# A decoder layer's prelude: items by tile of a batch, five split buffers, earlier stack loads

## The diff under test

The 16 items go by batch, by tile, by chunk, and query before key. The split has five buffers instead of three, and the parts' buffers move to another region. Group 0's stacks are loaded behind four items; those of groups 1 and 2 are loaded behind item 9's store, once the first batch's eight items are stored. The values blocks go behind items 3, 5, 11 and 13, and 32 units (eight runs of four) are interleaved from item 10 on. The load of x (`rows`) moves from the end of the prelude to ScalarE's attention, behind its loop.

```diff
--- before.py
+++ after.py
@@ -55,7 +55,7 @@
 LATER_KEY = -1e30
 RING = 3
 UNIT_STEP = 400
-ITEMS = 3
+ITEMS = 5
 QUERY_PARTS = (0, 0, 0, 1, 1, 2)
 KEY_PARTS = (0, 1, 2, 0, 1, 0)
 STACK = len(QUERY_PARTS) * HD
@@ -128,6 +128,14 @@
     def output_at(self, s, lag):
 
         return [(back, c) for back in (1, 0) for c in range(CPB) if self.last[c] + lag == s + self.ns * back]
+
+
+
+ORDER = [(n + CPB * b, m) for b in range(B) for tile in range(KD) for n in range(CPB) for m in (tile, KD + tile)]
+LAST_ITEM = len(ORDER) - 1
+VALUES_BEHIND = {3: 0, 5: 1, 11: 2, 13: 3}
+UNITS_BEHIND = {10: 0, 11: 1, 12: 3, 13: 4, 14: 6, 15: 7}
+UNITS_BEHIND_VALUES = {2: 2, 3: 5}
 
 
 
@@ -213,7 +221,7 @@
         v_all = feat_b[:].rearrange("p k t -> p (k t)").rearrange("p (n t r) -> p n t r", n=NN, t=QT)
         whole = carve(region_m, "m", [ITEMS, CH])
         rest = carve(region_m, "m", [ITEMS, CH])
-        parts = carve(region_m, "m", [ITEMS, 3, CH], BF16)
+        parts = carve(region_r, "rp", [ITEMS, 3, CH], BF16)
         ctxT_s = carve(region_m, "m", [KD, B * SKV])
         ntop_r = carve(region_m, "m", [P])
         wo_s = carve(region_w, "w", [KD, D])
@@ -360,7 +368,7 @@
         ROUNDS = (TILES - 5) // 6
         assert 6 * ROUNDS + 5 == TILES
 
-        EARLY_UNITS = [range(3 * e, 3 * e + 3) for e in range(6)]
+        EARLY_UNITS = [range(4 * e, 4 * e + 4) for e in range(8)]
 
         @block.sync
         def _(sync):
@@ -424,16 +432,17 @@
                     zero_slots(n)
 
 
-            for n in range(NCH):
-                for m in range(4):
-                    store_parts(4 * n + m, n, m, (q_parts_d, k_parts_d)[m // KD], m % KD)
-                if n == CPB - 1:
-                    wait_stored(4 * CPB)
+            for it, (n, m) in enumerate(ORDER):
+                store_parts(it, n, m, (q_parts_d, k_parts_d)[m // KD], m % KD)
+                if it == 3:
+                    wait_stored(4)
                     sync.wait_ge(set_up, 5)
                     load_stacks(ss, 0, 0)
-            load_stacks(ss, 1, 1)
+                if it == 9:
+                    wait_stored(8)
+                    load_stacks(ss, 1, 1)
+                    load_stacks(ss, 2, 2)
             wait_stored(N_ITEMS)
-            load_stacks(ss, 2, 2)
             sync.wait_ge(v_ready, 2 * NCH)
             attention(SELF, ss)
 
@@ -643,13 +652,8 @@
                 act.wait_ge(rest_ready, it + 1)
                 act.activation(parts[:, it % ITEMS, 1, :], rest[:, it % ITEMS, :], ACT.Copy).then_inc(part2_ready, 1)
 
-            for n in range(NCH):
+            def take_values(n):
                 b, c = divmod(n, CPB)
-                part1(4 * n)
-                for it in range(4 * n + 1, 4 * n + 4):
-                    part1(it)
-                    part2(it - 1)
-                part2(4 * n + 3)
                 for v in range(2):
                     act.wait_ge(v_ready, 2 * n + v + 1)
                     for u in range(2):
@@ -657,9 +661,13 @@
                                              PS[:, 4 + v, u * D:(u + 1) * D].rearrange("p (g r) -> p g r", g=NG), ACT.Copy)
                     ins.then_inc(v_taken, 1)
 
-            act.wait_ge(v_ready, 2 * NCH)
-            act.wait_ge(ctx_step, 8)
-            act.dma_start(rows[:], x.rearrange("b (t p) d -> p (b t) d", p=P)).then_inc(rows_in, 16)
+            part1(0)
+            for it in range(1, N_ITEMS):
+                part1(it)
+                part2(it - 1)
+                if it - 1 in VALUES_BEHIND:
+                    take_values(VALUES_BEHIND[it - 1])
+            part2(LAST_ITEM)
 
             def attention(A, s, probs):
                 def exponentials(n):
@@ -674,6 +682,7 @@
                 with act.Fori(0, LOOPS) as i:
                     for p in range(RING):
                         exponentials(RING * i + p)
+                act.dma_start(rows[:], x.rearrange("b (t p) d -> p (b t) d", p=P)).then_inc(rows_in, 16)
                 exponentials(NN - 2)
                 exponentials(NN - 1)
 
@@ -931,24 +940,17 @@
 
             pe.wait_ge(wqkv_in, 16)
             pe.wait_ge(gate_out, 4)
-            for n in range(NCH):
-                last = n == NCH - 1
-                if n == CPB:
-                    project_keys()
-                if last:
-                    first_units(range(0))
+            def project_item(it):
+                n, m = ORDER[it]
                 pe.wait_ge(xT_in[n], 16)
-                for m in range(4):
-                    if n:
-                        pe.wait_ge(whole_ready, 4 * (n - 1) + m + 1)
-                    for k in range(KD):
-                        mm = pe.matmul(PS[:, m, :], wqkv_s[:, k, m * P:(m + 1) * P], feat_a[:, k, n * CH:(n + 1) * CH],
-                                       start=(k == 0), stop=(k == KD - 1))
-                    mm.then_inc(projected, 1)
-                    if last:
-                        first_units(EARLY_UNITS[m])
-                if n == CPB:
-                    project_values()
+                if it >= 4:
+                    pe.wait_ge(whole_ready, it - 3)
+                for k in range(KD):
+                    mm = pe.matmul(PS[:, it % 4, :], wqkv_s[:, k, m * P:(m + 1) * P], feat_a[:, k, n * CH:(n + 1) * CH],
+                                   start=(k == 0), stop=(k == KD - 1))
+                mm.then_inc(projected, 1)
+
+            def project_self_values(n):
                 if n:
                     pe.wait_ge(v_taken, 2 * n)
                 for v in range(2):
@@ -958,8 +960,22 @@
                             mm = pe.matmul(PS[:, 4 + v, u * D:(u + 1) * D], feat_a[:, k, t0:t0 + P], wqkv_s[:, k, 2 * D:3 * D],
                                            start=(k == 0), stop=(k == KD - 1))
                     mm.then_inc(v_ready, 1)
-                    if last:
-                        first_units(EARLY_UNITS[4 + v])
+
+            for it in range(N_ITEMS):
+                if it == 8:
+                    project_keys()
+                if it == 10:
+                    project_values()
+                project_item(it)
+                if it in UNITS_BEHIND:
+                    if it == 10:
+                        first_units(range(0))
+                    first_units(EARLY_UNITS[UNITS_BEHIND[it]])
+                if it in VALUES_BEHIND:
+                    n = VALUES_BEHIND[it]
+                    project_self_values(n)
+                    if n in UNITS_BEHIND_VALUES:
+                        first_units(EARLY_UNITS[UNITS_BEHIND_VALUES[n]])
             first_units(range(EARLY_UNITS[-1].stop, SELF.nu))
 
 
@@ -1241,13 +1257,18 @@
                     v.tensor_tensor(xv_all[0:SKV, NG * b:NG * (b + 1), :], PS[0:SKV, 6, b * D:(b + 1) * D].rearrange("p (g r) -> p g r", g=NG),
                                     bv_b[0:SKV].rearrange("p (g r) -> p g r", g=NG), ALU.add).then_inc(ctx_step, 1)
 
-            def take_whole(it, make):
+            def take_whole(it):
                 r = it % ITEMS
+                n, m = ORDER[it]
                 v.wait_ge(projected, it + 1)
                 if it >= ITEMS:
                     v.wait_ge(part1_ready, it - ITEMS + 1)
                     v.wait_ge(rest_ready, it - ITEMS + 1)
-                make(whole[:, r, :]).then_inc(whole_ready, 1)
+                if m < KD:
+                    c = n % CPB
+                    v.tensor_tensor(whole[:, r, :], PS[:, it % 4, :], gate[:, m, c * CH:(c + 1) * CH], ALU.mult).then_inc(whole_ready, 1)
+                else:
+                    v.tensor_copy(whole[:, r, :], PS[:, it % 4, :]).then_inc(whole_ready, 1)
 
             def take_rest(it):
                 r = it % ITEMS
@@ -1256,21 +1277,6 @@
                     v.wait_ge(part3_ready, it - ITEMS + 1)
                 v.tensor_tensor(rest[:, r, :], whole[:, r, :], parts[:, r, 0, :], ALU.subtract).then_inc(rest_ready, 1)
 
-            def gated(m, c):
-                return lambda dst: v.tensor_tensor(dst, PS[:, m, :], gate[:, m, c * CH:(c + 1) * CH], ALU.mult)
-
-            def copied(m):
-                return lambda dst: v.tensor_copy(dst, PS[:, m, :])
-
-            def split(first, makes, between=lambda k: None):
-                take_whole(first, makes[0])
-                between(0)
-                for k, make in enumerate(makes[1:]):
-                    take_whole(first + k + 1, make)
-                    take_rest(first + k)
-                    between(k + 1)
-                take_rest(first + len(makes) - 1)
-
             def take_unit(A, s, n, k, bank0=0):
                 i, kc, h0, nh, w = A.units[k]
                 v.wait_ge(s.unit_ready, (A.nu + 1) * n + k + 1)
@@ -1283,16 +1289,22 @@
 
 
             v.wait_ge(gate_out, 4)
-            for n in range(NCH):
-                if n == CPB:
-                    split_context()
-                if n == NCH - 1:
+            for it in range(N_ITEMS):
+                if it == 10:
                     take_context_values()
                     v.wait_ge(set_up, 5)
```

(16 more changed lines are left out.)

## What the kernel has to compute

```python
def attn(x, w_qkv, w_out, bandha_gate):       # B, T, D = 2, 1024, 256; 16 heads of 16
    q, k, v = split(x @ w_qkv, 3)             # then to heads
    q = q * sigmoid(gate by head and phase of the token)
    scores = where(causal, q @ k.T / sqrt(16), -inf)
    return (softmax(scores) @ v) @ w_out

x = layernorm(x + attn(x, ...))
x = layernorm(x + cross_attn(x, ctx, mask))   # 77 context rows
x = layernorm(x + moe(x))                     # shared SwiGLU and 2 of 16 experts
```

## Baseline

| What | Value |
|---|---|
| time, median of 3 runs | 857.85 us (855.32 to 859.39) |
| profiled execution, its own time | 856.15 us |
| profiled execution, span | 854.4 us |
| PE busy over the span | 759.0 us (89%) |
| DVE, ACT, POOL busy | 460.7, 292.9, 169.8 us |
| DMA queue q1 (issued by SP) | 59.70 MB, 28.4% of 16 engines' span |
| prelude, 0 to 114.3 us of the span | up to the first exact score (line 844) |

### Profiler output for the unedited kernel

How to read it: one execution, slowest core, us unless ns; L and a number is a source line. 1 busy time by engine, 2 the same in 40 slices (tenths; PEclk the granted TensorE clock), 3 DMA queues, 4 the chain that set the end, 5 groups by cost and what they waited for, 6 DMA issues and landing times.

```text
span 854.4 us, 12615 instructions
## 1 busy us (share of the span) xinstructions
PE 759.0 (89%) x4025; PEld 390.4 (46%) x4051; DVE 460.7 (54%) x947; ACT 292.9 (34%) x453; POOL 169.8 (20%) x206
## 2 busy tenths in 40 slices
PE   4967658998998998979898998899999999989995
PEld 2633123333333333435571175465566666655563
DVE  1646748788888788244563585321133333332556
ACT  1522025555655554661115823011122222211221
POOL 5422011212112112231201200670000000017500
PEclk8999679999999999999977997999999999999998
DMA  9472930634724710300000079620022222223301
GB/s 270 135 149 93 198 67 3 111 48 68 112 38 74 109 41 0 76 1 0 2 5 4 2 262 348 208 105 25 12 76 86 87 86 86 86 65 103 102 25 49
DMA packets 75837, 72.96 MB, mean 85 GB/s; under 512 B 32063, under 2 KB 69772, under 8 KB 74252
## 3 DMA queue, kind: packets, MB, share of 16 engines
q1 hardware_dynamic: 67804, 59.70, 28.4%
q0 software_dynamic: 3072, 8.39, 3.1%
q10 hardware_dynamic: 4920, 4.35, 2.5%
HBM read 47.05 MB, written 25.03 MB: 84 GB/s over the span
## 4 chain that ended last, share of the span: by engine, by line
PE 73%; DVE 14%; issue 4%; ACT 4%; DMA 3%; SPq 1%; POOL 0%; another core or an unknown queue 0%; DVEq 0%; ACTq 0%
PE PS L1107 13%; PE PS L1149 10%; PE PS L858 8%; PE PS L797 7%; DVE tops L1277 7%; PE PS L1117 6%; PE PS L1168 5%; PE PS L844 5%; PE PS L985 3%; PE PS L1048 3%; PE PS L816 2%; PE PS L1001 2%; PE PS L945 2%; ACT region_r L718 2%; PE PS L1139 1%
## 5 line engine op out<-in xcount | busy, mean ns | idle before, releaser
L1277 DVE TENSOR_REDUCE tops<-PS 128x1 f32<-128x512 f32 (+3 forms) x304 | 185.5, 654 | 50.2 <-PE PS L802 31.4
L671 ACT ACTIVATE region_r<-PS 128x1024 f32<-128x1024 f32 (+2 forms) x192 | 145.8, 809 | 126.8 <-PE PS L844 125.4
L797 PE MATMUL PS<-region_r 96*128 96x512 bf16 (+3 forms) x384 | 114.0, 343 | 28.1 <-DVE tops L1277 21.5
L1107 PE MATMUL PS<-feat_b,region_s 128*128 128x512 f32 (+1 forms) x256 | 118.4, 609 | 0.8 <-DVE region_m L1639 0.8
L844 PE MATMUL PS<-region_r 128*128 128x512 bf16 (+3 forms) x362 | 84.1, 325 | 13.9 <-DMA region_r<-region_r 11.8
L797 PEld LDWEIGHTS PS<-region_r 96*128 96x128 bf16 x384 | 34.0, 99 | 131.6 <-DVE tops L1277 115.1
L1149 PE MATMUL PS<-region_r,region_m 128*128 x188 | 88.7, 594 | 0.4 <-ACT region_m L744 0.4
L858 PE MATMUL PS<-region_r 128*32 128x512 f32 (+3 forms) x768 | 81.4, 498 | 0.1
L548 POOL TENSOR_SCALAR_AFFINE_SELECT region_r<-region_r 128x512 f32<-128x512 f32 x64 | 40.7, 636 | 201.4 <-ACT region_r L671 201.3
L1587 DVE TENSOR_TENSOR region_w<-region_m,PS 128x512 f32<-128x512 f32 x32 | 21.9, 687 | 99.8 <-PE PS L1107 99.8
L1107 PEld LDWEIGHTS PS<-feat_b,region_s 128*128 128x128 f32 x256 | 50.1, 196 | 52.1 <-issue 50.5
(11 more groups left out here) (140 smaller groups left out, 856.2 us busy)
## 6 DMA issues: line engine op xcount, KB each, us to landing
region_r<-in_rw_dram SPq DMA_DIRECT2D x12, 1024.0 KB, 12.2
region_r<-q_parts_d SPq DMA_DIRECT2D x48, 128.0 KB, 4.8
region_r<-k_parts_d SPq DMA_DIRECT2D x48, 128.0 KB, 8.2
slots_x_d<-ntop SPq DMA_DIRECT2D x8, 768.0 KB, 10.6
region_m<-slots_x_d SPq DMA_DIRECT2D x47, 128.0 KB, 2.0
slots_y_d<-region_m SPq DMA_DIRECT2D x47, 128.0 KB, 1.7
q_parts_d<-region_m SPq DMA_DIRECT2D x8, 384.0 KB, 2.5
k_parts_d<-region_m SPq DMA_DIRECT2D x8, 384.0 KB, 2.6
```

Of the source, the lines that this page charges most:

```text
L671: act.activation(probs[:, st % A.slots, 2 * hp:2 * hp + 2, q0:CH], PS[:, 2 + 2 * hp:4 + 2 * hp, q0:CH], ACT.Exp, scale=SCALE).then_inc(s.e ...
L797: mm = pe.matmul(bank[:, a * w:(a + 1) * w], q_st[0:A.max_rows, p, h0 + a, i * P:(i + 1) * P], k_st[0:A.max_rows, p, h0 + a, kc * CH:kc * ...
L1107: mm = pe.matmul(PS[:, 2 * (h % 2) + w, :], ws[:, k, h * P:(h + 1) * P], feat_b[:, k, bass.ds(n * CH, CH)], start=(k == 0), stop=(k == KD ...
L1277: v.tensor_reduce(tops[:, h0:h0 + nh, i, kc], PS[:, bank0 + k % 2, 0:nh * w].rearrange("p (a w) -> p a w", a=nh), AX.X, ALU.max).then_inc( ...
```

## Forecast, written ahead of the run

The prediction took the kernel's start as bound by a chain of waits, not a full engine. Bounds ending 11 us sooner (18 less about 7) plus 6 for the top rows gave 17 us: 841 us, between 833 and 851.

## On the chip

Change in run time: -1.0%.

The change made the kernel faster, by about half of what was forecast: 849.42 us (median of 4 runs, 845.54 to 851.89) against 858.62 us (855.32 to 859.83), a ratio of 0.990 with a 95% interval of 0.9857 to 0.9942. That is 9.2 us.

A forecast was written before the change was run, and what follows sets the result against it.

The forecast's parts named there:

- 18 us of earlier start of the score bounds: Start of the kernel: group 0 waits for four items, not eight, so bounds start some 18 us sooner than 68.5 us.
- 7 us for the items and the values block: Behind the bounds' earlier start: two more items and one more values block, about 7 us, so bounds end near 91.
- 6 us for the top rows: After the bounds: with stacks earlier and x later, top rows take about 3 us instead of 9, 6 us gained.
- split and store of the first four items: Ahead of group 0's stacks: after projections end near 27.3 us, split and store take about 7 us.
- The issue and transfer of the stacks: Group 0's stacks, after the stores: 13.4 us for issue and transfer, putting the stacks at about 48 us.
- The danger that was named: Stack loads hold stores until five buffers fill; DVE starves the bounds by over 20 us, about 862 us; slower, chance 0.05.

## Review

### Why 17 us were forecast and 9 came

**Two terms were mis-sized, and one of them left out a wait.** The forecast was 841 us, from 18 us of earlier start of the score bounds (the units), less 7 us for the items and the values block that now stand behind that start, plus 6 us for the top rows. Measured from the first projection, the three terms are 13.9, 11.6 and 6.4 us. That sums to 8.7 us instead of 17, and the time fell by 9.2, from 858.62 to 849.42. Of the 8.3 us missing from the sum, 4.6 lie in the second term and 4.1 in the first; the third was 0.4 better.

**The main cause of the shortfall: units in runs of four, over two PSUM banks, among the items.** The term of 7 us is about the busy time of two items and one values block (1.73 us twice and 3.46); what TensorE and VectorE wait for each other at the units was put at nothing. The units run through two banks in turn. In a run of four TensorE writes two, then waits until VectorE has read them, writes two more, and only then starts the next item; VectorE, for its part, gets to a run only behind the last item's copy and subtraction, and then waits for the next item. TensorE's waits at the units were 7.9 us before the change and 12.1 after. The stretch of the units took 47.0 us, neither engine full in it: TensorE busy 33.7, VectorE 31.1. With runs of two in its place, and the units left over moved behind the last item, the stretch took 39.4 us, TensorE's waits were 3.4, and the kernel took 840.56 us. That this meets the forecast's 841 is luck in its parts: against 18, 7 and 6 us, its three terms are 13.6, 4.0 and 6.8. Moving the units without any interleaving does not explain the gain: with all of them behind the last item the kernel took 846.06 us and the units ended only 0.6 us sooner than in the changed kernel, though at a lower granted clock. Nor does the number of units among the items fit: with 16 of them in four runs of four, instead of 14 in runs of two, the kernel took 850.58 us, 8.8 us under the kernel before instead of 16.5, though there the values blocks also stood without units.

**How the 7.6 us between 47.0 and 39.4 divide is read from the traces, not shown by a run.** TensorE waits for VectorE at the units 12.1 us in the changed kernel and 3.4 with runs of two. In the changed kernel two items also take 3.42 and 3.05 us instead of 1.73, some 3.0 us, at TensorE's lower clock. Whether runs of four without the clock's fall would still cost as much was not tried, nor were runs of four and of two in the same places.

**The earlier start was over-read, and the way to it was longer.** The 18 us set a start at 50 us against 68.5, and 68.5 was the start of the third unit: the first unit of the old kernel ran at 66.4. That is 2.1 us. In the changed kernel the first unit ran 35.1 us behind the first projection and not 32.6, and what it waited for last, 0.8 us, was group 0's stacks. Three views show it: the first unit in the kernel before; in the kernel after, VectorE's wait (in brackets) and the issue of group 0's stacks; and the wait of TensorE's units there for the stacks (us, times):

```profile
66.38 0.63 PE L797 MATMUL PS<-region_r 96*128 96x128 bf16 x4
```

```profile
33.88 0.69 DVE L1269 TENSOR_TENSOR region_m<-PS,region_s 128x512 f32<-128x512 f32 x1 [3.59 <-PE PS L949]
...
39.82 2.65 SPq L407 DMA_DIRECT2D region_r<-q_parts_d  x6
```

```profile
DMA region_r<-k_parts_d: 0.8, 1
```

The forecast gave split and store of the first four items 7 us. They took 11.2: the four were projected by 28.7 us, and the stacks were issued at 39.8. VectorE takes the next item out of PSUM before it subtracts for the last one, so item 3's subtraction waited 3.6 us for the projection of item 4, which stands behind a values block. The issue and transfer of the stacks took 14.4 us, to 54.2, instead of 13.4. TensorE came to the first unit 0.8 us before that; on its own way two waits are new, 1.4 us for ScalarE, which takes the values out between its split parts, and 0.9 us for VectorE's split of the context. No run removed any of these waits.

**The top rows came out as forecast, with a correction of their cause.** The gap from the last unit to the first score fell from 12.5 to 6.1 us. The forecast had the top rows in one queue with the stacks and the load of x, but x goes through ScalarE's queue. Its load is the smaller half. Moving it alone, in the kernel before, took 2.2 us off the gap (time 855.86 us against 857.08, which is within the noise): there x was in flight from 86.1 to 115.3 us, beside the top rows, whose last transfer fell from 9.04 us to 6.08. Putting it back alone, in the changed kernel, added 3.0 us to it (852.65 us), by holding up the last item's store, behind which the top rows are issued. The rest, 3.4 to 4.2 us, is put down to stacks 1 and 2 having landed before the top rows are issued; no run moved the stack loads alone.

**The danger that was named did not decide.** The forecast's losing case was stores held behind the stack loads until VectorE starved. Stores did queue there: ScalarE waited 5.3 us for the store of item 4, until 55.2 us. With five buffers that was the only such wait. It cost VectorE 0.9 us, just ahead of its first row maxima, and not over 20.

### What to carry to other kernels

Here work put into the gaps of another stage was hidden only as far as its buffers reach: with two banks, a run of two could be written while the other engine was still on the previous item, and each unit more made both engines take turns. So price an interleaved run by the segment that it makes (item, run, wait), and not by the busy time of its parts; a kernel with no interleaving at all, whose units ended as soon here, is the quick test. When an early start is forecast, follow each transfer back through the order in which every engine takes its work, and not through durations alone. And when a small transfer is late, look for the big one on which its issuing waits, as well as for the one in flight beside it.

### What the runs showed of the hardware

TensorE's granted clock fell in the middle of the stage, behind runs in which it waited for VectorE. Windows of the kernel after (the clock is the third number from the end of each line):

```profile
60.00:63.00 3.00, 2.15 (x6) 0.53 (x5) 1.32 (x3) 0.59 (x1) 0.00 (x0) 0.73 1.10 234
...
76.00:79.00 3.00, 2.61 (x5) 0.48 (x3) 1.21 (x3) 0.48 (x1) 0.00 (x0) 0.55 0.97 131
69.90:72.00 2.10, 2.10 (x7) 0.67 (x5) 1.13 (x3) 0.00 (x0) 0.00 (x0) 1.00 1.21 164
```

The items that ran into the first two took 3.42 and 3.05 us, for part of them near the lower of the clock's two levels, half speed; the one in the third took 1.73. Between the runs of two and with no interleaving no item was slow: the longest matmul of an item took 0.65 and 0.59 us there from 52 us on, against 1.06 in the kernel after. The Trainium skill, "TensorE: Matmul & The Clock Gate", section "A second HAM failure mode: psum-queue depth-cycling", tells of a kernel whose pauses between groups of matmuls, as it goes round its PSUM banks, made the clock swing between half and full and cost throughput. This trace agrees in the swing, 0.73 and 0.55 against 1.00, and in its cost, 3.42 and 3.05 us against 1.73 for the same four matmuls; that the pauses caused it, no run here shows by itself.

With the 2 MB load of x put back on ScalarE's queue and in flight from 96.8 to 106.5 us, a store of 384 KB on SyncE's queue took 7.70 us, against 2.5 for the same store in the kernel after, where x is loaded later. The mean busy share of the DMA engines was 1.02 from 100 to 105 us. The small top rows, issued at 106.3 as x landed, took 1.85 us.
